# Down weights of the experts laid out anew in DRAM, zero products at the start, and an earlier load of one modulation row

**Trace summary.** How to read it: one execution, slowest core, us unless ns; L and a number is a source line. 1 busy time by engine, 2 the same in 40 slices (tenths; PEclk the granted TensorE clock), 3 DMA queues, 4 the chain that set the end, 5 groups by cost and what they waited for, 6 DMA issues and landing times.

```text
span 423.6 us, 7589 instructions
## 1 busy us (share of the span) xinstructions
PE 366.6 (87%) x2615; PEld 302.3 (71%) x2633; DVE 274.6 (65%) x579; ACT 193.9 (46%) x549; POOL 162.3 (38%) x138
## 2 busy tenths in 40 slices
PE   4879889898999999899999989999949999666664
PEld 2767678697788899787899878897724666544444
DVE  3399788879977767986775995776864334213215
ACT  2557866344765544757725467641103333111210
POOL 2447844344853405756244587220034221000002
PEclk9699999999999999999999998999999999898989
DMA  7990001000000010000001006996958999999952
GB/s 250 388 290 2 2 2 51 0 2 1 3 31 2 2 50 0 0 31 0 0 0 50 2 0 220 326 300 213 272 152 303 274 263 261 249 251 270 268 118 99
DMA packets 19602, 52.90 MB, mean 125 GB/s; under 512 B 2580, under 2 KB 9332, under 8 KB 19576
## 3 DMA queue, kind: packets, MB, share of 16 engines
q1 hardware_dynamic: 18536, 49.61, 40.1%
q0 software_dynamic: 768, 2.62, 2.1%
q10 hardware_dynamic: 272, 0.33, 0.3%
HBM read 50.18 MB, written 2.38 MB: 124 GB/s over the span
## 4 chain that ended last, share of the span: by engine, by line
PE 44%; DVE 20%; DMA 13%; issue 9%; SPq 6%; ACT 5%; POOL 2%; DVEq 0%; POOLq 0%; ACTq 0%
PE bank L1370 8%; PE bank L1300 7%; DMA rotation<-in_w_down_b 6%; PE bank L1355 6%; PE bank L1569 4%; PE bank L1328 3%; PE bank L1610 3%; DVE nmax L847 3%; SPq L382 3%; ACT area L587 3%; DMA mod_s<-mod_d 2%; SPq L377 2%; PE bank L1621 2%; DMA rows_d<-row_s 2%; PE bank L1344 2%
## 5 line engine op out<-in xcount | busy, mean ns | idle before, releaser
L469 POOL TENSOR_TENSOR rotation<-rotation 128x512 f32<-128x512 f32 x40 | 57.0, 1426 | 63.1 <-ACT rotation L555 62.8
L1300 PE MATMUL bank<-h_cur,weights 128*128 128x256 f32 x480 | 69.3, 299 | 4.3 <-DVE mixing L863 2.2
L1300 PEld LDWEIGHTS bank<-h_cur,weights 128*128 128x128 f32 x480 | 63.3, 201 | 9.6 <-DVE mixing L863 4.0
L587 ACT ACTIVATE area<-bank,nmax 128x128 f32<-128x128 f32 (+1 forms) x128 | 52.3, 422 | 33.0 <-DVE nmax L847 32.9
L481 POOL TENSOR_TENSOR area<-area,rinv 128x512 f32<-128x512 f32 x32 | 36.7, 1167 | 45.2 <-DVE rinv L853 45.2
L1370 PE MATMUL bank<-weights,split_s 128*128 128x256 f32 x384 | 50.3, 286 | 1.5 <-DVE split_s L875 1.3
L1370 PEld LDWEIGHTS bank<-weights,split_s 128*128 128x128 f32 x384 | 47.3, 191 | 3.5 <-issue 2.8
L554 ACT ACTIVATE rotation<-bank 64x512 f32<-64x512 f32 x40 | 23.8, 595 | 38.4 <-DVE area L834 38.0
L1197 DVE SCALAR_TENSOR_TENSOR area<-area,bank 128x176 f32<-128x176 f32 x16 | 5.4, 337 | 51.4 <-ACT area L713 51.4
L1355 PE MATMUL bank<-mixing 128*128 128x512 f32 x144 | 37.3, 403 | 0.3 <-DVE mixing L869 0.3
L1569 PE MATMUL bank<-split_s 128*128 128x256 f32 x256 | 37.6, 305 | 0.0
(11 more groups left out here) (152 smaller groups left out, 622.0 us busy)
## 6 DMA issues: line engine op xcount, KB each, us to landing
slots<-in_w_gate SPq DMA_DIRECT2D x11, 704.0 KB, 13.9
slots<-in_w_up SPq DMA_DIRECT2D x11, 704.0 KB, 16.9
slots<-in_w_down_a SPq DMA_DIRECT2D x11, 384.0 KB, 17.4
slots<-in_w_down_b SPq DMA_DIRECT2D x11, 320.0 KB, 20.9
rotation<-in_w_gate SPq DMA_DIRECT2D x3, 704.0 KB, 13.8
rotation<-in_w_up SPq DMA_DIRECT2D x3, 704.0 KB, 18.1
slots<-in_wq SPq DMA_DIRECT2D x4, 512.0 KB, 9.9
slots<-in_wo SPq DMA_DIRECT2D x4, 512.0 KB, 10.5
```

The lines of the kernel that those rows point to most:

```text
L469: nc.gpsimd.tensor_tensor(swap_s[:, r % 2], swap_s[:, r % 2], sin.unsqueeze(1).to_broadcast([P, 2, SEQ]), ALU.mult).then_inc(sin_done, 1)
L587: last = nc.scalar.activation(dst[:, g % 2, h, :], scores[:, n * w:(n + 1) * w], ACT.Exp, bias=nmax[:, g % 2, col:col + 1], accum_out=psum ...
L1300: last = mm(dst[:, i * SEQ:(i + 1) * SEQ], by_feature(k)[:, u, c, h * HD:(h + 1) * HD], h_cur[:, v, c, :], start=(c == u == v == 0), stop= ...
```

**Old kernel.**

- runs: 434.68, 422.06, 424.53 us; median 424.53
- profiled execution: 425.43 us, span of the core 423.6 us, granted clock 0.97
- TensorE products (PE) busy: 366.6 us, 87%
- VectorE, ScalarE, GpSimd busy: 274.6, 193.9, 162.3 us
- transfers: 52.90 MB, mean 125 GB/s
- chain of waits, by engine: PE 44%, DVE 20%, DMA 13%, issue 9%, SP's queue 6%

**Computes.**

```python
mod = (_silu(c) @ wmod).reshape(4, 6, 1, -1)
sa, ca, ga, sb, cb, gb = (mod[:, i] for i in range(6))
ga = (2 * (ga >= 0) - 1) * jnp.maximum(jnp.abs(ga), 0.25)      # gb likewise
h = _layernorm(x) * (1 + ca) + sa
x = x + ga * attention(h, wq, wk, wv, wo)
h = _layernorm(x) * (1 + cb) + sb
x = x + gb * ffn(h)
# ffn, for expert e with its gathered tokens buf[e] (32 x 256), inner width 176:
g = jnp.einsum('ech,ehi->eci', buf, w_gate)
u = jnp.einsum('ech,ehi->eci', buf, w_up)
y = jnp.einsum('eci,eih->ech', jax.nn.silu(g) * u, w_down)
# y goes back to its tokens, weighted; shared(h) is added
```

**Modification.**

- SyncE copies the down weights within DRAM, behind the first loads, into a tensor `w_down` with 128 partitions a group. It takes the first 128 of the 176 inner rows of even experts and the last 128 of odd ones as one part; the remaining 48 rows of an even and an odd expert share a second part, with 32 partitions of zeros between them. A group's down weights are then one load of 6 KB a partition.
- The hidden values are transposed in two halves of 128 columns, and ScalarE copies them in four pieces (even and odd experts) in place of two; the pieces' zeros are set once.
- TensorE multiplies zeros (19 products of 512 columns) in three places ahead of the first projection.
- The load of the modulation row is issued before the loads of slots 0 to 3, in place of behind them; before slots 0 and 1 SyncE waits for the copies.

```diff
-        SLOT = 2 * PER * DC * INTER + 2 * PER * D
+        SLOT = 2 * PER * DC * INTER + PER * D + PER // 2 * D
...
-            wa = base[0:IA, 2 * n:2 * n + PER * D].rearrange("p (j d) -> p j d", j=PER)
-            wb = base[0:IB, 2 * n + PER * D:SLOT].rearrange("p (j d) -> p j d", j=PER)
-            return gu, wa, wb
+            wa = base[:, 2 * n:2 * n + PER * D].rearrange("p (j d) -> p j d", j=PER)
+            wb = base[:, 2 * n + PER * D:SLOT].rearrange("p (j d) -> p j d", j=PER // 2)
+            return gu, wa, wb, base[:, 2 * n:SLOT]
+
+        def expert_cols(a, e):
+
+            return a.rearrange("p (k e s) -> p k e s", e=2, s=CAP)[:, :, e]
...
+        w_down = nc.dram_tensor("w_down", (GROUPS, P, PER * D + PER // 2 * D), F32, kind="Internal").ap()
...
+            def lay_down():
+
+                n = P - 2 * REST
+                for k in range(PER // 2):
+                    even, odd = [[w[:, :, (2 * k + e) * D:(2 * k + e + 1) * D] for w in (w_down_a, w_down_b)]
+                                 for e in range(2)]
+                    main_even, main_odd = [w_down[:, :, (2 * k + e) * D:(2 * k + e + 1) * D] for e in range(2)]
+                    rest = w_down[:, :, (PER + k) * D:(PER + k + 1) * D]
+                    sp.dma_start(main_even[:, 0:IA], even[0]).then_inc(down_laid, 16)
+                    sp.dma_start(main_even[:, IA:], even[1][:, 0:P - IA]).then_inc(down_laid, 16)
+                    sp.dma_start(rest[:, P - REST:], even[1][:, P - IA:]).then_inc(down_laid, 16)
+                    sp.dma_start(main_odd[:, 0:IA - REST], odd[0][:, REST:]).then_inc(down_laid, 16)
+                    sp.dma_start(main_odd[:, IA - REST:], odd[1]).then_inc(down_laid, 16)
+                    sp.dma_start(rest[:, 0:REST], odd[0][:, 0:REST]).then_inc(down_laid, 16)
+                sp.wait_ge(sentinels, 4)
+                for k in range(PER // 2):
+                    rest = w_down[:, REST:P - REST, (PER + k) * D:(PER + k + 1) * D]
+                    sp.dma_start(rest.rearrange("g p d -> p g d"),
+                                  zero_s[0:n].bitcast(F32).unsqueeze(1).to_broadcast([n, GROUPS, D]))\
+                       .then_inc(down_laid, 16)
+
+            lay_down()
...
             def load_down(u, g):
-                gu, wa, wb = slot(u)
-                sp.dma_start(wa.rearrange("p j d -> p (j d)"),
-                             w_down_a[bass.ds(g, 1)].rearrange("g p n -> (g p) n")).then_inc(in_wd[u], 16)
-                sp.dma_start(wb.rearrange("p j d -> p (j d)"),
-                             w_down_b[bass.ds(g, 1)].rearrange("g p n -> (g p) n")).then_inc(in_wd[u], 16)
+                sp.dma_start(slot(u)[3], w_down[bass.ds(g, 1)].rearrange("g p n -> (g p) n")).then_inc(in_wd[u], 16)
...
                 sp.wait_ge(row_stored, 16 * b)
+                sp.wait_ge(h2_ready if isinstance(b, int) else post_done, b)
+                sp.dma_start(mod_s[:], mod_d[bass.ds(b, 1), :].rearrange("b n -> (b n)").partition_broadcast(P))\
+                  .then_inc(in_modrow, 16)
                 if isinstance(b, int):
 
                     sp.wait_ge(pj_full, PJ_USES * b + PJ_ROPE[-1] + 1)
+                    sp.wait_ge(down_laid, 16 * DOWN_COPIES)
                     load_slot(0, 0)
...
-                sp.wait_ge(h2_ready if isinstance(b, int) else post_done, b)
-                sp.dma_start(mod_s[:], mod_d[bass.ds(b, 1), :].rearrange("b n -> (b n)").partition_broadcast(P))\
-                  .then_inc(in_modrow, 16)
...
-                    nc.scalar.activation(hid_ta, ht_bank[0:IA, 0:P], ACT.Copy)
-                    nc.scalar.activation(hid_tb, ht_bank[0:IB, P:2 * P], ACT.Copy).then_inc(hid_t_ready, 1)
+                    if isinstance(g, int) and g == 1:
+                        act.wait_ge(hid_clear, 1)
+                    for e in range(2):
+                        main, rest = ht_bank[:, e * P:(e + 1) * P], ht_bank[:, (1 - e) * P:(2 - e) * P]
+                        half = slice(HALF, P) if e == 0 else slice(0, HALF)
+                        nc.scalar.activation(expert_cols(hid_ta, e), expert_cols(main, e), ACT.Copy)
+                        last = nc.scalar.activation(expert_cols(hid_tb, e)[half], expert_cols(rest, e)[half], ACT.Copy)
+                    last.then_inc(hid_t_ready, 1)
...
+            def keep_clock(n):
+
+                for _ in range(n):
+                    mm(work[1][:], zero_s[:, 0:P], zero_s[:], start=True, stop=True, skip_group_check=True)
+
+            pe.wait_ge(sentinels, 4)
+            keep_clock(9)
 
             pe.wait_ge(in_mod_t, 16)
...
             modulation_t(0)
+            keep_clock(6)
             pe.wait_ge(in_ident, 16)
             first_rows(0)
+            keep_clock(4)
...
-                    nc.tensor.transpose(ht_bank[0:IA, 0:P], hid_x[:, 0:IA], ident[:])
-                    nc.tensor.transpose(ht_bank[0:IB, P:2 * P], hid_x[:, IA:INTER], ident[:]).then_inc(ht_full, 1)
+                    nc.tensor.transpose(ht_bank[:, 0:P], hid_x[:, 0:P], ident[:])
+                    nc.tensor.transpose(ht_bank[:, P:2 * P], hid_x[:, REST:INTER], ident[:]).then_inc(ht_full, 1)
...
-                            last = mm(y_bank[CAP * j:CAP * (j + 1), 0:D], hid[:, CAP * j:CAP * (j + 1)], w[:, j, :],
-                                      start=(i == 0), stop=(i == 1))
+                            last = mm(y_bank[CAP * j:CAP * (j + 1), 0:D], hid[:, CAP * j:CAP * (j + 1)],
+                                      w[:, j if i == 0 else j // 2, :], start=(i == 0), stop=(i == 1))
```

More of the change, by code:

```diff
@@ L44 @@
 IA, IB = 96, 80
+REST = INTER - P
+HALF = P // 2
 SM = [128, 128, 96]
@@ L50 @@
 ROUNDS = GROUPS // RING
+DOWN_COPIES = 14
 BIG = 3.0e38
@@ L172, in bass_adaln_attention_moe @@
         hid_x = area[:, 3808:3984]
-        hid_ta = area[0:IA, 3984:4112]
-        hid_tb = area[0:IB, 4112:4240]
+        hid_ta = area[:, 3984:4112]
+        hid_tb = area[:, 4112:4240]
         gb_all = area[:, 4240:5264].rearrange("p (b d) -> p b d", b=BATCH)
@@ L285, in bass_adaln_attention_moe @@
                                                             sem("hi_ready"), sem("lo_ready"))
+        hid_clear, down_laid = sem("hid_clear"), sem("down_laid")
         w_ready, place_ready, back_done, exp_step, acc_done, out_scaled = (
@@ L372, in _ @@
             sp.dma_start(swd_s[0:SM[2], 2, :], sw_down[256:SHARED, :]).then_inc(in_tail, 16)
+            def lay_down():
[18 more added lines that the diff above has]
+            lay_down()
             def load_gate_up(u, g):
-                gu, wa, wb = slot(u)
+                gu = slot(u)[0]
                 for m, w in enumerate((w_gate, w_up)):
@@ L1183, in _ @@
             tail.shared_out()
+            V.memset(hid_tb, 0.0).then_inc(hid_clear, 1)
             dve.wait_ge(in_iota, 16)
@@ L1614, in group_step @@
                 if ends:
-                    gu, wa, wb = slot((u - 1) % RING)
+                    wa, wb = slot((u - 1) % RING)[1:3]
                     pe.wait_ge(hid_t_ready, g)
@@ L1627, in fill, with fill_down @@
                 return 32 * (g // RING + 1)
+            def fill_down(g):
+                return 16 * (g // RING + 1)
             for u in range(PEELED):
@@ L1634, in _ @@
                     pe.wait_ge(post_free, post_base(BATCH - 1) + len(AT_END))
-                group_step(u, u, ends=u > 0, back=u > 2, count=gathered(u), fills=fill(u), ended=fill(u - 1))
+                group_step(u, u, ends=u > 0, back=u > 2, count=gathered(u), fills=fill(u), ended=fill_down(u - 1))
             with pe.Fori(0, ROUNDS) as k:
@@ L1639, in _ @@
                     group_step(RING * k + g, g % RING, count=16 * (RING // ROW_BUFS) * k + gathered(g),
-                               fills=32 * k + fill(g), ended=32 * k + fill(g - 1))
-            group_step(GROUPS, GROUPS % RING, rows=False, ended=fill(GROUPS - 1))
+                               fills=32 * k + fill(g), ended=16 * k + fill_down(g - 1))
+            group_step(GROUPS, GROUPS % RING, rows=False, ended=fill_down(GROUPS - 1))
             even, odd = (GROUPS - 2) % 2, (GROUPS - 1) % 2
```

**Predicted.** The prediction took the transfer of expert weights to bound the kernel where the change acts most. Its terms, 9 + 1.5 + 2.6 + 2 = 15 us, led from 424.5 to about 409 us, range 399 to 421.

**Effect.** New time over old: 0.938, so faster.

The changed kernel takes 396.25 us (395.52 to 396.86) against 423.29 us (421.06 to 434.68) for the kernel before: ratio 0.938, interval 0.933 to 0.943. The forecast was 409 us, 399 to 421: the sign is right, the gain is 27 us by the medians where 15 were forecast.

What follows compares the result with a forecast made beforehand.

Steps and rivals of the forecast that it cites:

- The step that failed: the rates: Expert weight loads: gate and up at 310 GB/s, down at 207; all at the fast rate, 8.1 to 7.2 us a group.
- the term forecast as 9 us: Expert stage: down weights on 128 partitions shorten each group's load from 8.1 to 7.2 us, about 9 us over ten groups.
- The smaller terms: Ahead of the expert stage's gain: first projection 1.5 us, VectorE's wait for the last modulation 2.6, last store of rows 2.
- zero products that keep the first projection at speed: First projection: 24 products took 5.50 us; kept at speed they save up to 2.6 us, of which 1.5 counted.
- a wait of VectorE's for the last modulation row: Ahead of the expert stage: VectorE's wait of 2.6 us for the last row's modulation goes entirely.
- the last store of rows: On the chain at 9.69 us, beside loads of slots that now end sooner; 2 us counted as gain.
- The rival that did not come: DRAM copies ahead of the first modulation's store: at a third of 310 GB/s, about 470 us; slower had chance 0.11.
- The condition: Copies queue ahead of the first modulation's store, ready at 61.5 us; VectorE uses that modulation just before 97 us.
- the forecast's harmless case: Copies within DRAM from about 30 us on: at 310 GB/s they take 41 us and are hidden.

**Why the prediction had the sign right and the gain too small.**

**The main cause.** The down weights went to 96 and to 80 of the 128 partitions, and such loads slowed all the transfers that were in flight with them, the gate and up weights on 128 partitions too. With all loads on 128 partitions the rate in the expert stage rises from about 260 to 410 GB/s. The clearest run is the kernel before with nothing changed but that its two loads of down weights write all 128 partitions (the last group's excepted), with 15% more bytes a group: 402.5 us in place of 421.1. The reverse holds too: the changed kernel with the same bytes loaded on 96 and on 32 partitions takes 430.6 us. One load or two makes little difference: two loads on all partitions take 397.7 us. And the new layout without the zero products and without the early modulation takes 398.4 us.

One could still suppose that only the down loads are slow, and that the gate and up loads beside them go at full rate. The single packets in the traces decide this. A packet of 5,632 bytes carries one partition's row of gate or up weights. From 318 to 406 us of the kernel before it took 299 ns on average: 238 ns in half microseconds in which no packet of down weights started, and 413 ns where 60 to 80% of the weight packets that started were of down weights. In the changed kernel (318 to 372 us) the same packet took 221 ns, and 220 to 222 whatever the share of down weights. The down packets of 4,096 bytes took 320 ns in the kernel before, and 163 when its loads were widened to all partitions.

The Trainium skill, page "SBUF — State Buffer", section "Door 1: The DMA port swizzle", says that the bandwidth of a transfer hangs on how many of 16 ports its partitions reach, that partitions 0 to 63 lie behind eight of them and 64 to 127 behind the other eight, and gives 196 against 328 GB/s for 64 and 128 partitions at 1 MiB. By that a load on 96 or 80 partitions puts 64 of its rows on one half of the ports. The direction agrees with these runs; that full loads beside them slow down as well (299 against 221 ns a packet) is what the runs add. No run here looks at a single port, so the mechanism inside is not shown.

**The step that failed: the rates.** The forecast read slices of 4.35 us as two kinds of loads, gate and up at 310 GB/s and down at 207, and so went from 8.1 to 7.2 us a group, 9 us for ten groups. It gave each kind of load a rate of its own, took the faster one from a mean, and did not ask what would bound the stage once the transfers no longer did. Here are shorter slices, 0.75 us each, of 340 to 370 us, first of the kernel before, then of the changed one (DMA is the busy share in tenths):

```profile
DMA  9899998999999999999999999999999999999999
GB/s 225 178 176 141 191 229 184 273 268 339 412 379 307 201 244 152 143 225 239 242 256 301 368 439 354 269 227 203 152 184 262 208 268 302 330 398 374 231 246 180
```

```profile
DMA  9999999999999999999999999999999999999999
GB/s 378 427 389 399 440 397 425 427 379 419 406 408 442 419 378 406 407 413 422 398 431 391 411 421 400 436 409 419 419 414 423 415 398 438 410 425 400 431 416 413
```

Before, the rate wanders between 141 and 439 GB/s; 310 was the mean of a mixture, not the speed of a load on 128 partitions. After, the same loads of gate and up weights go at 410. The busy share is at nine tenths in both, so it does not tell the two apart: it is made up of the packets' times, and the same packet took 299 ns before and 221 after. The profile of the kernel before, in 40 slices of its whole span, already showed 388 GB/s at the same busy share in the first loads:

```profile
DMA  7990001000000010000001006996958999999952
GB/s 250 388 290 2 2 2 51 0 2 1 3 31 2 2 50 0 0 31 0 0 0 50 2 0 220 326 300 213 272 152 303 274 263 261 249 251 270 268 118 99
```

The transfers from 250 us on, in slices of 4.35 us, had one slice at 400 GB/s as well. That was the rate to reckon with.

**What the stage then costs.** A group needs its weights and a gather of 0.164 MB (2.62 MB over 16 groups). Before, the transfers from 316 to 408 us went at 260 GB/s on average; ten groups of 2.16 + 0.164 MB at that rate make 89 us, nearly the whole of that stretch: the transfers bound it. After, ten groups of 2.23 + 0.164 MB at 410 GB/s make 58 us, and TensorE's 16 groups at 4.69 us make 75 us: TensorE now bounds the stage. From the first gather to TensorE's last product it took 103.6 us before and 79.2 after; the term forecast as 9 us measured 24.4. The layout without the zero products and the early modulation took the same 79.2, so all of this is the layout's. With TensorE as the limit, a still faster load should bring next to nothing here; no run tried one.

**The smaller terms.** 6.1 us were forecast for three of them: 1.5 for zero products that keep the first projection at speed, 2.6 for a wait of VectorE's for the last modulation row, 2 for the last store of rows. The first gather starts at 308.17 us in place of 312.79, 4.6 us earlier. That this is near the forecast is partly luck, since two of the three terms did not come as forecast:
- The zero products show no gain. They kept the first projection at speed (24 products in 3.13 us in place of 5.50), but the clock fell a little later, and the product that started at 28.18 us before starts at 28.13 after:

```profile
20.00:22.00 2.00, 0.00 (x0) 0.00 (x0) 2.00 (x4) 0.59 (x1) 0.21 (x1) 0.98 1.07 365
22.00:24.00 2.00, 1.36 (x3) 1.16 (x4) 1.84 (x4) 1.77 (x3) 1.33 (x1) 0.50 1.10 349
24.00:26.00 2.00, 2.00 (x6) 1.52 (x5) 1.14 (x1) 0.39 (x1) 2.00 (x2) 0.50 1.10 348
26.00:28.00 2.00, 2.00 (x6) 1.52 (x6) 1.81 (x3) 0.21 (x1) 0.06 (x1) 0.50 1.15 339
```

  These are stretches of the changed kernel: window, length, busy time of PE, PEld, DVE, ACT and POOL, granted clock, DMA share, GB/s. TensorE does nothing from 20 to 22 us, since the value products wait for ScalarE's part of the rotation; then the granted clock is 0.50, the level of 1.2 GHz, and the 12 value products take 5.49 us. In the kernel before the slow stretch lay at 13 to 19 us. Even without this fall, little was to be had: the step of VectorE that the product at 28.13 us also needs ended at 27.21 us, 0.9 us earlier than before. Other traces scatter by more than the term (the same product starts at 26.27 and 28.56 us in two kernels with the zero products, at 28.59 and 29.90 in two without), so a small gain is not excluded.
- VectorE's step behind the last modulation starts at 289.07 us in place of 290.95, but the early load can account for 0.6 us at most. That step also needs products of TensorE's, and in the kernel before these ended only at 290.32 us (287.21 + 3.11): for most of the wait of 2.6 us the step waited for both. From TensorE's instructions in order of time, in the kernel before:

```profile
287.21 3.11 PE L1370 MATMUL bank<-weights,split_s 128*128 128x256 f32 x24 [0.21 <-DVE split_s L875]
```

  The other 1.3 us are TensorE's. From the chains of waits, first of the kernel before, then of the changed one:

```profile
254.55 0.90 PE bank L1344 x4
255.45 2.56 PE bank L1300 x12
```

```profile
254.65 0.63 PE bank L1393 x4
255.27 1.45 PE bank L1349 x12
```

  The 12 products end at 258.01 us before and at 256.72 after; from 254 to 258 us the granted clock was 0.60 and 1.00. But the changed kernel with two loads on all partitions, which has the zero products and the early load too, had 0.71 there. So nothing shows that the change took this fall of the clock away.
- The store of rows left the chain, as forecast, and VectorE's routing took its place. From VectorE's step behind the last modulation to the first gather it took 21.8 us before and 19.1 after: 2.7 us where 2 were forecast. This part is the layout's: it is 19.1 us as well with the layout alone and with the kernel before whose loads were widened, and 21.2 with the loads on 96 and 32 partitions.

All that is not the layout is worth about 2.2 us by the medians (398.4 us with the layout alone, 396.25 for the whole change); the two were not measured side by side, and the intervals, 0.937 to 0.953 and 0.933 to 0.943, overlap.

**The rival that did not come.** The copies within DRAM might have held up the first modulation row. They went at 266 to 385 GB/s, were over at about 70 us, and VectorE's step that uses the row stands at 97.31 us where it stood at 97.23. The condition was read rightly; the forecast's harmless case, 41 us of copies at 310 GB/s, is about what happened.

**What to carry to other kernels.**

Where transfers bound a stage, look at which partitions each load writes before its bytes: here loads on part of the partitions cost more than loads on all of them with 15% more bytes, and slowed their neighbours in the queue. The quickest trial is to widen the loads to 128 partitions with rows that nobody reads; here that had about seven tenths of the gain (ratio 0.957 against 0.938) without copies or new products. Take the attainable rate from a stretch of the same profile in which only full loads run, in short slices, not from the mean of a mixture; the busy share did not show it here. Then ask which engine bounds the stage at that rate. And before a wait is counted as a gain, look at what else the waiting step needs, and when that ends.

**What the runs showed of the hardware that was not expected.**

- Loads on 96 and 80 partitions took the whole queue from 410 to about 260 GB/s, with slices of 0.75 us as low as 141, at an unchanged busy share of nine tenths; packets of the full loads beside them took 299 in place of 221 ns. Cutting the same rows into 96 and 32 partitions does it as well (266 GB/s from 340 to 370 us), although all partitions get equal bytes in the end.
- A single core drew about 410 GB/s from DRAM for some 55 us on end. The Trainium skill, page "HBM Reference", section "Specifications (TRN2)", puts a core streaming alone at about 425 GB/s; the measurement lies 4% below that.
- Copies within DRAM in rows of 1 KB went at about 330 GB/s of data, a little slower than the loads ahead of them (331 to 404 GB/s), and did not move the attention work beside them (VectorE's step at 97.31 against 97.23 us).
